# Rounding to int8 by two VectorE casts in place of two ScalarE additions

### What is the reference?

```python
s = jnp.einsum('bhqd,bhkd->bhqk', q, k)          # 16 heads of 64, q scaled by 1/8
attn = jnp.where(causal, 1.0 + s + 0.5 * s * s, 0.0)
o = jnp.einsum('bhqk,bhkd->bhqd', attn, v) / (jnp.sum(attn, -1, keepdims=True) + 1e-6)
x = _layernorm(x + o.transpose(0, 2, 1, 3).reshape(b, t, dim) @ Wo.T)
# quantized product of the normalized x, all inside one token's row of 1024
amax = jnp.max(jnp.abs(x2d), axis=-1, keepdims=True)
x_scale = jnp.maximum(amax, 1e-6) / 127.0
x_q = jnp.clip(jnp.round(x2d / x_scale), -128, 127).astype(jnp.int8)
acc = lax.dot_general(x_q, weight_q, (((1,), (1,)), ((), ())), preferred_element_type=jnp.int32)
x = _layernorm(x + acc.astype(jnp.float32) * x_scale * weight_scale[None, :] + bias)
```

### What does the change do?

Both roundings of a tile leave ScalarE. VectorE, after its scaling into `t6`, casts to a new int8 tile `xq8` and casts that back to the f16 tile `xq`. The f32 tile `t7` is gone. The waits that named ScalarE's semaphore now name VectorE's; those for the scaling's buffer and the transposes' source are of this kind. ScalarE keeps the eviction of the transposes, GpSimd its two operations.

```diff
-    t7 = [ef(nc.sbuf_tensor(f"t7{i}", [128, D], F32)) for i in range(2)]
+    xq8 = [ef(nc.sbuf_tensor(f"xq8{i}", [128, D], I8)) for i in range(2)]
...
         if t >= 2:
-            wv.append((sSc, rnd2_done[t - 2]))
+            wv.append((sDV, rnd2_done[t - 2]))
...
-        def mk2a(s, t=t):
-            return s.activation(t7[t % 2][:, :], t6[t % 2][:, :], AF.Copy,
-                                bias=MAGIC)
-        plan.op("scalar", mk2a, waits=[(sDV, rnd1_done[t])], incs=[(sSc, 1)])
-        wv = [(sSc, sSc.n)]
+        def mk2a(v, t=t):
+            return v.tensor_copy(xq8[t % 2][:, :], t6[t % 2][:, :])
+        plan.op("vector", mk2a, waits=[(sDV, rnd1_done[t]), (sDV, sDV.n)],
+                incs=[(sDV, 1)])
+        wv = [(sDV, sDV.n)]
         if t >= 2:
             wv.append((sPE, tr_done[t - 2]))
-        def mk2b(s, t=t):
-            return s.activation(xq[t % 2][:, :], t7[t % 2][:, :], AF.Copy,
-                                bias=-MAGIC)
-        plan.op("scalar", mk2b, waits=wv, incs=[(sSc, 1)])
-        rnd2_done[t] = sSc.n
+        def mk2b(v, t=t):
+            return v.tensor_copy(xq[t % 2][:, :], xq8[t % 2][:, :])
+        plan.op("vector", mk2b, waits=wv, incs=[(sDV, 1)])
+        rnd2_done[t] = sDV.n
...
-        wpe = [(sSc, rnd2_done[t]), (sIO, n_const)]
+        wpe = [(sDV, rnd2_done[t]), (sIO, n_const)]
```

### What did one profiled run look like?

One profiled execution on the slowest core, in us unless ns is written; L12 is line 12 of the kernel. 1 busy time (PEld: TensorE's weight loads), 2 busy tenths in 40 slices (PEclk: granted clock), 3 DMA queues, 4 the chain that ended last, 5 costly groups with the idle time before them and its releaser, 6 DMA issues.

```text
span 928.3 us, 8715 instructions; the slowest of 8 cores (918.7 to 928.3 us)
## 1 busy us (share of the span) xinstructions
PE 617.0 (66%) x2688; PEld 221.9 (24%) x2688; DVE 430.3 (46%) x729; ACT 407.8 (44%) x435; POOL 95.2 (10%) x100
## 2 busy tenths in 40 slices
PE   0339949955997787777787778777259912269900
PEld 0014413421442222222222222222023402134400
DVE  0003202321334556666666666666339963337742
ACT  0000000000008997988888888889103346743300
POOL 1100010012000000000000000000010049930000
PEclk9999968976998989988989888999669965569955
DMA  6650040035200011111101010010154400000035
GB/s 116 103 101 1 12 68 12 1 54 81 47 1 1 1 24 35 25 34 25 35 25 35 24 35 25 24 36 24 35 162 166 145 16 0 0 1 1 0 136 226
DMA packets 14831, 43.87 MB, mean 47 GB/s; under 512 B 2244, under 2 KB 2756, under 8 KB 13764
## 3 DMA queue, kind: packets, MB, share of 16 engines
q0 software_dynamic: 8192, 23.07, 13.0%
q1 hardware_dynamic: 6596, 20.25, 6.7%
HBM read 44.11 MB, written 8.52 MB: 57 GB/s over the span
## 4 chain that ended last, share of the span: by engine, by line
PE 36%; DMA 24%; ACT 19%; issue 11%; DVE 9%; POOL 0%; DVEq 0%; ACTq 0%; POOLq 0%; SPq 0%
ACT uab L462 15%; PE pq L235 10%; PE oab L505 8%; DMA xs<-x_tok 7%; PE pa L778 6%; DMA wbuf<-wqt 6%; PE pv L289 6%; PE ps L442 4%; DMA wbuf<-wvt 3%; DMA wbuf<-wkt 3%; DVE ot_fin L375 2%; ACT t L709 2%; DVE uab L470 2%; ACT xq L716 2%; PE pt L747 2%
## 5 line engine op out<-in xcount | busy, mean ns | idle before, releaser
L462 ACT ACTIVATE uab<-ps,consts 128x1024 f16<-128x1024 f32 (+1 forms) x320 | 320.6, 1081 | 55.6 <-PE ps L442 55.3
L505 PE MATMUL oab<-uab,vz 128*65 128x512 f16 (+3 forms) x640 | 194.5, 389 | 61.9 <-DVE uab L485 31.6
L235 PE MATMUL pq<-xTsb,wbuf 128*128 128x512 f16 x512 | 127.6, 413 | 67.4 <-DMA wbuf<-wqt 52.5
L442 PE MATMUL ps<-qT,kT 64*128 64x512 f16 (+3 forms) x640 | 124.9, 387 | 22.8 <-ACT uab L462 20.9
L485 DVE TENSOR_SCALAR uab<-uab 128x1024 f16<-128x1024 f16 x192 | 79.4, 422 | 104.6 <-ACT uab L462 104.6
L462 ACT ACT_TABLE_LOAD x1 | 1.3, 1283 | 278.8 <-PE ps L442 278.8
L235 PEld LDWEIGHTS pq<-xTsb,wbuf 128*128 128x128 f16 x512 | 51.4, 102 | 143.2 <-issue 91.7
L505 PEld LDWEIGHTS oab<-uab,vz 128*65 128x65 f16 x640 | 48.2, 116 | 143.7 <-issue 142.8
L597 PE MATMUL py<-woT,ot_fin 128*128 128x512 f16 x256 | 59.6, 390 | 26.9 <-DMA ot_fin<-ob_tmp 25.4
L289 PE MATMUL pv<-wbuf,xTsb 128*128 128x512 f16 x256 | 60.8, 399 | 20.9 <-DMA wbuf<-wvt 18.4
L470 DVE SCALAR_TENSOR_TENSOR uab<-uab,tri_sb 128x256 f16<-128x256 f16 x128 | 54.4, 425 | 42.5 <-ACT uab L462 40.9
(11 more groups left out here) (63 smaller groups left out, 401.7 us busy)
## 6 DMA issues: line engine op xcount, KB each, us to landing
rzb<-rzscr POOLq DMA_DIRECT2D x16, 512.0 KB, 4.7
xs<-x_tok SPq DMA_DIRECT2D x16, 512.0 KB
xTsb<-xT POOLq DMA_DIRECT2D x8, 512.0 KB, 5.3
out<-xs SPq DMA_DIRECT2D x8, 512.0 KB
out<-t SPq DMA_DIRECT2D x8, 512.0 KB
wbuf<-wqt POOLq DMA_DIRECT2D x8, 256.0 KB, 6.1
wbuf<-wkt POOLq DMA_DIRECT2D x8, 256.0 KB, 3.5
wbuf<-wvt POOLq DMA_DIRECT2D x8, 256.0 KB, 3.5
```

The source lines that it names most:

```text
L235: return t.matmul(ps[:, qcc * 512:(qcc + 1) * 512], lhs, rhs, start=(fi == 0), stop=(fi == NCH - 1))
L442: return t.matmul(ps[:, ab * 512 + js: ab * 512 + 512], lhs, rhs, start=True, stop=True, tile_position=(r0, 0))
L462: return s.activation(dst, src, AF.Square, bias=c_rs, scale=c_rs)
L505: return t.matmul(ob[0:65, ab * 512 + js: ab * 512 + 512], lhs, rhs, start=(kt == 0), stop=(kt == 4 * qc + 3))
```

### What were the times without the change?

| what | before |
|---|---|
| time, median of 3 | 931.81 us (930.77 to 933.03) |
| the profiled execution: its time, its span | 929.96 us, 928.3 us |
| busy, whole span | PE 617.0 us, DVE 430.3, ACT 407.8, POOL 95.2 |
| window 780 to 800 us: busy | PE 4.41 us, DVE 5.00, ACT 14.09, POOL 19.26; PEclk 0.50 |
| line 709, ScalarE, x16 | 1060 ns each |
| line 716, ScalarE, x16 | 1057 ns each |
| line 702, VectorE scaling, x16 | 1649 ns each on average |
| line 757, ScalarE eviction of transposes, x16 | 1012 ns each |
| line 298, VectorE cast from PSUM, 128x1024 f16<-f32, x16 | 1225 ns each |

### What was expected?

VectorE and GpSimd taking turns were to bound the quantizing stage at 5.26 us per tile against 4.36; over 15 periods plus last cast and transposes the product starts 13.6 us later, giving 945.5 us, range 932 to 949.

### What happened to the run time?

Run time went up by 1.4%.

The changed kernel takes 944.4 us (median of 9) against 930.28 us for the kernel before (median of 10, measured beside it). The ratio is 1.014, with a 95% interval of 1.0116 to 1.0164: the change makes the kernel slower by about 13 us (11 to 15). In two of the nine executions, 969.0 and 984.2 us, one half of the chip ran at a lower clock; the ratio leaves them out, and the other seven have a median of 943.7. The profiled execution took 947.73 us with a span of 945.7 us.

A forecast was written before the change was run, and what follows sets the result against it.

The forecast's parts named there:

- What bounds the stage: Quantizing stage: alternating VectorE and GpSimd operations set 5.26 us per tile, against 4.36 for the row of ScalarE and transposes.
- VectorE and GpSimd exclude each other, and the new casts take part: Quantizing stage: the engines alternate, and both new SBUF-to-SBUF casts were expected to join, like the scaling.
- Where the turn falls: Per tile after a scaling: gap and first cast 0.9, GpSimd's scaling 1.07, second cast 0.55, GpSimd's add 2.19, scaling 0.55.
- That the stage lies on the path: Product after the quantizing stage: starts at 837.6 instead of 824.0, 13.6 us later; its gapless matmuls set the end.
- The rival, casts that don't exclude GpSimd at 1.22 us each: Quantizing stage: scaling still held by GpSimd's add, period 4.3 to 4.4 us, time 931 us; chance within 0.2% 0.14.
- The 906 us given for nothing held at all: Quantizing stage, within that rival: whole time 906 us were nothing held; chance of faster by over 0.2% 0.09.

### Why was the prediction right?

The prediction gave 945.5 us, a slowdown, and the kernel takes 944.4. The main cause is that VectorE and GpSimd take turns in the quantizing stage: with the casts on VectorE the turns make 5.16 us per tile, where the row of ScalarE and TensorE had made 4.36, and the stage (from the first scaling to the first matmul of the product) grows from 69.75 to 81.79 us. The mechanism is the predicted one. That the number came within 1.1 us is partly luck: the stage was forecast to grow by 13.6 us and grew by 12.0, and the kernel before took 930.3 us beside the changed one, not the 931.8 from which the forecast started. Its steps, one by one:

- **What bounds the stage.** Before, a tile of the quantizing stage was a closed row: two ScalarE roundings, the transposes, ScalarE's eviction, 4.36 us. That row, not the turns, set the pace: with GpSimd's two operations held back in the kernel before, the scaling fell from 1.65 to 0.81 us and the stage stayed at 69.7 us. After, the chain of waits in the stage is VectorE alone at 5.16 us per tile. The prediction said 5.26.
- **VectorE and GpSimd exclude each other, and the new casts take part.** This is shown from two sides. With GpSimd's two operations per tile held back until the roundings were done, and the same VectorE instructions, the stage took 39.4 us instead of 81.8, the second cast 0.69 us instead of 1.44 and the scaling 0.81 instead of 2.82. With GpSimd in place but the roundings led through PSUM, each pass took longer (1.23 us) and neither it nor GpSimd's scaling was held, and the stage fell to 71.0 us. So the change is slow neither because of three passes on VectorE, which by themselves need 2.38 us per tile, nor because a byte cast is slow (0.69 us when nothing holds it), but because the engines take turns: per tile three VectorE operations and two of GpSimd end one after another, 0.79 + 1.08 + 0.54 + 2.19 + 0.56 = 5.16 us.
- **What the Trainium skill says of it.** The Trainium skill's page "SBUF — State Buffer", section "SBUF: two separate sides", describes a port pair that VectorE and GpSimd share as an exclusive lock, held for the whole instruction, which VectorE needs in its two-port modes or, against a GpSimd operation that reads SBUF, for two SBUF inputs. By that rule the casts through SBUF should be held, passes with PSUM on one side not, and the sum of two SBUF tiles should be held; the trace agrees in all three (1.44 us against 0.69; 1.23 us beside a running GpSimd operation; 3.26 us against 1.23). The Trainium skill's page "VectorE: DVE Perf Modes", section "What auto-detection actually checks", asks of a 2x two-port pass a single source and a destination in SBUF, with outermost dimensions even or equal, and names no dtype for it; the 694 ns of both casts, with int8 on one side, agree with that, beside 1225 ns for a pass from PSUM.
- **Where the turn falls.** That the cast right behind the scaling gets in ahead of GpSimd, while the second cast and the next scaling wait, came out so: the first cast is the only one of the three not held. Its term was the one mis-sized: 0.9 us from the end of the scaling to the end of the cast was forecast, 0.79 measured. With it the period was forecast 0.10 us too long, and over 15 periods that is the 1.5 us by which the forecast stage (83.3 us) exceeds the measured one (81.8).
- **That the stage lies on the path.** The product's matmuls start 12.0 us later after the first scaling, on all 8 cores, and what follows them keeps its length (62.3 us against 62.9). The ratio, 1.4% of 930 us, gives 13 us with an interval of 11 to 15, and the 12.0 us of the stage lie in it.
- **The rival, casts that don't exclude GpSimd at 1.22 us each, time about unchanged.** It was wrong for casts through SBUF, and right for what it described: with the roundings through PSUM the passes took 1.23 us, the period was 4.41 and the kernel took 933.7 us beside 932.2. The 906 us given for nothing held at all does not fit its casts of 1.22 us: it needs a tile 1.6 us shorter than 4.36, about 2.7 us, while one scaling of 0.82, two casts of 1.22 and gaps of 0.25 make 3.5, by the same sum about 918 us (an estimate).
- **Why the load off ScalarE brought nothing.** With one of the two casts on ScalarE again the stage repeats every 4.36 us and the kernel takes 930.4 us beside 932.2; with both on VectorE it repeats every 5.16. The second cast adds its 0.8 us to the turns, and what ScalarE is spared is not on the path any more.

The gain that the move could have brought exists: 30.4 us in the stage (69.7 to 39.4) when GpSimd is out of the way. Placing GpSimd's work in the product stage instead gives half of it back (62.9 to 77.9 us there), because VectorE's sum of two SBUF tiles takes turns with it as well; that kernel took 918.2 us beside 932.2, a ratio of 0.983. For the kernel before, the same postponement is a plain loss, 946.6 us.

### What carries over to other kernels?

Before moving work to VectorE, look in the timeline at what GpSimd does in that stage: if a VectorE operation ends at a fixed distance after GpSimd's whenever it was called, much of its recorded length is waiting (here 0.75 us of a cast's 1.44, 2.0 of a scaling's 2.82), and a further SBUF-to-SBUF pass adds a turn. Then sum the turns of both engines per tile, not the load of either. A hold-up costs nothing while another engine's row is longer, and becomes the path as soon as the held engine is the one that paces the stage.

### What did the runs show of the hardware?

- A VectorE operation from SBUF to PSUM (f32, 128x1024) takes 1228 ns and one from PSUM 1225 ns; both run beside GpSimd unhindered, and GpSimd's operations keep the 1.19 and 2.34 us that they take alone. SBUF to SBUF the same shape takes 694 ns as a cast and 813 as a scaling with two per-partition scalars.
- A held operation ends less than its own full length after the one that held it: the scaling 0.55 to 0.56 us after GpSimd's, of 0.81 alone, the second cast 0.54 of 0.69, GpSimd's scaling 1.07 to 1.08 of 1.19 and its add 2.19 of 2.34. What part of an operation is done before or during the hold-up no row shows.
- Who goes first when both engines have an operation waiting is not settled by these runs. With one cast on ScalarE, a scaling started at 760.85, 0.08 us before the unhindered cast ahead of it ended, and ran ahead of a GpSimd operation called at 760.32, which then recorded 2.24 us. Later in the same run a scaling started at 776.10, again 0.08 us before the cast ahead of it ended, and GpSimd's add, called at 775.78, ran first. In the later case the cast ahead had itself been held (1.44 us); whether that decides is not shown.
